# The first part of k0 loaded from ScalarE's queue, and two weight tiles folded before the splits

### Which function is being tuned?

```python
# _L0_cond_ref: a modulated projection
ys = y * scale                                   # scale = 1 / sqrt(256)
d = rsqrt(einsum('bi,io->bo', ys * ys, weight * weight) + EPS)
h = einsum('bsi,io->bso', x * ys[:, None, :], weight) * d[:, None, :]
# _L0_ffn_ref: three layers with weights of +1 and -1, from bool matrices
h = concatenate([h, -h], axis=-1)                # 256 -> 512
h = relu(s0 * (h @ where(k0, 1, -1))) * 2        # 512 -> 1024
h = relu(s1 * (h @ where(k1, 1, -1))) * 2        # 1024 -> 1024
h = s2 * (h @ where(k2, 1, -1))                  # 1024 -> 256
out = x + h
```

### What does the change do?

The 128 KB load of k0's tiles 0 and 1 is issued by ScalarE, right after the small activation that loads its Sqrt table, and no longer by SyncE as its sixth load. VectorE folds tiles 0 and 1 right after `demod`, ahead of the first split.

```diff
@@ sync
             sp.dma_start(x_sb[:, 1, 1], x11).then_inc(x_in[1][1], 16)
-            for i, (a, z) in enumerate(K0_LOADS):
-                sp.dma_start(k0_sb[:, a:z], (k00, k01)[i]).then_inc(k0_in[i], 16)
+            sp.dma_start(k0_sb[:, SPLIT_M:KH], k01).then_inc(k0_in[1], 16)
             n = KH // K1_LOADS
@@ scalar
             act.activation(root[:, 0:1], idle[:, 0:1], ACT.Sqrt).then_inc(root_table, 1)
+            act.dma_start(k0_sb[:, 0:SPLIT_M], k00).then_inc(k0_in[0], 16)
             act.wait_ge(w_in, 16)
@@ vector
             dve.wait_ge(demod_made, 1)
-            split_proj(0, 0)
             fold(0)
             fold(1)
+            split_proj(0, 0)
             split_proj(0, 1)
```

### What did one profiled run look like?

One profiled execution on the slowest core, in us unless ns is written; L12 is line 12 of the kernel. 1 busy time (PEld: TensorE's weight loads), 2 busy tenths in 40 slices (PEclk: granted clock), 3 DMA queues, 4 the chain that ended last, 5 costly groups with the idle time before them and its releaser, 6 DMA issues.

```text
span 56.6 us, 687 instructions; the slowest of 8 cores (55.8 to 56.6 us)
## 1 busy us (share of the span) xinstructions
PE 53.0 (94%) x272; PEld 45.4 (80%) x272; DVE 18.8 (33%) x43; ACT 13.9 (25%) x26; POOL 13.0 (23%) x20
## 2 busy tenths in 40 slices
PE   4989999999999999999999999999999999999910
PEld 4968988998888888888888888888888888899900
DVE  0017059999986304004040040310402204052130
ACT  4514334557665003040040300402104012000000
POOL 2008000005999999940000000000000000000000
PEclk9999999999999999999999999999999999999999
DMA  0575989981000000000000000000000000003402
GB/s 0 119 245 129 224 231 262 327 292 38 0 0 0 0 0 0 0 0 0 0 0 0 0 0 0 0 0 0 12 0 0 0 0 0 0 0 123 144 11 93
DMA packets 2290, 3.18 MB, mean 56 GB/s; under 512 B 240, under 2 KB 1392, under 8 KB 2288
## 3 DMA queue, kind: packets, MB, share of 16 engines
q1 hardware_dynamic: 2288, 3.15, 19.1%
HBM read 2.63 MB, written 0.52 MB: 56 GB/s over the span
## 4 chain that ended last, share of the span: by engine, by line
PE 88%; DMA 6%; DVE 1%; issue 0%
PE bank L349 74%; PE bank L303 6%; DMA small_sb<-in_small_dram 6%; PE bank L311 3%; PE bank L337 3%; PE bank L299 1%; DVE y_sb L290 1%
## 5 line engine op out<-in xcount | busy, mean ns | idle before, releaser
L349 PE MATMUL bank<-h_hi,wt 128*128 128x512 f32 (+1 forms) x100 | 23.7, 372 | 0.0
L349 PE MATMUL bank<-h_lo,wt 128*128 128x512 f32 (+1 forms) x100 | 23.7, 372 | 0.0
L349 PEld LDWEIGHTS bank<-h_hi,wt 128*128 128x128 f32 x100 | 17.8, 188 | 3.3
L349 PEld LDWEIGHTS bank<-h_lo,wt 128*128 128x128 f32 x100 | 17.8, 188 | 3.3
L278 DVE SCALAR_TENSOR_TENSOR h_lo<-bank,h_hi 128x512 fp32r<-128x512 f32 x8 | 5.5, 692 | 23.5 <-ACT h_hi L213 23.5
L177 POOL TENSOR_SCALAR wt<-k_sb,twice_sign,minus_sign 128x1024 fp32r<-128x1024 uint8 x8 | 9.5, 1201 | 7.6 <-DVE wt L252 7.6
L213 ACT ACTIVATE h_hi<-bank 128x512 fp32r<-128x512 f32 x8 | 4.8, 598 | 24.2 <-PE bank L349 24.2
L274 DVE SCALAR_TENSOR_TENSOR h_lo<-bank,h_hi 128x512 fp32r<-128x512 f32 x8 | 5.2, 688 | 0.6 <-ACT h_hi L210 0.6
L210 ACT ACTIVATE h_hi<-bank 128x512 fp32r<-128x512 f32 x8 | 4.7, 599 | 2.8 <-PE bank L349 1.5
L296 PE MATMUL bank<-const-bfloat16-1.0 128*128 128x128 bf16 x28 | 3.1, 312 | 0.8 <-PEq L400 0.8
L303 PE MATMUL bank<-x_sb,w_mod 128*128 128x256 f32 x16 | 3.6, 379 | 0.0
(11 more groups left out here) (27 smaller groups left out, 11.4 us busy)
## 6 DMA issues: line engine op xcount, KB each, us to landing
k_sb<-in_k_dram SPq DMA_DIRECT2D x5, 256.0 KB, 7.4
x_sb<-in_x_dram SPq DMA_DIRECT2D x4, 128.0 KB, 4.4
k_sb<-in_k_dram SPq DMA_DIRECT2D x1, 384.0 KB, 6.1
small_sb<-in_small_dram SPq DMA_DIRECT2D x1, 259.5 KB, 3.3
out_dram<-y_sb SPq DMA_DIRECT2D x1, 256.0 KB, 2.2
out_dram<-y_sb SPq DMA_DIRECT2D x2, 128.0 KB, 1.7
k_sb<-in_k_dram SPq DMA_DIRECT2D x1, 128.0 KB, 4.7
```

The source lines that it names most:

```text
L349: mm = pe.matmul(sums, weights[kt], h[part][:, kt, a:z], start=(part == 0 and kt == 0), stop=(part == 1 and kt == kts - 1))
```

### What were the times without the change?

| what | value |
|---|---|
| time, median of 3 runs | 58.32 us (58.2 to 58.37) |
| the profiled execution: its own time | 58.42 us |
| the profiled execution: span of the slowest core | 56.6 us |
| spans of the eight cores | 55.8 to 56.6 us |
| TensorE (PE) busy | 53.0 us, 94% of the span |
| VectorE (DVE) / ScalarE (ACT) / GpSimd (POOL) busy | 18.8 / 13.9 / 13.0 us |
| granted TensorE clock, every core | 1.000 |

### Did it help?

The edit cost 3.5% of the run time.

The change makes the kernel slower: 60.45 us (the median of 60.09, 60.4, 60.5 and 64.97 us) against 58.27 us, ratio 1.0353 with a 95% interval of 1.0303 to 1.0403.

The account below looks back on a forecast made before the run. The prediction took TensorE as the bound, busy without a hole from 4.07 us. The change added zero on that path, leaving 58.32 us, set at 58.36 us for sharing of the DMA engines; range 58.1 to 58.75 us.

Parts of the forecast that it names:

- The sum on the path: TensorE's chain from 4.07 us on: the moved load and folds lie beside it, so the change adds zero.
- the load is issued near 2.2 us: 128 KB load on ScalarE: issued near 2.2 us, after the small activation, sooner than needed; before, issued near 3.1 us.
- the sharing of the DMA engines: Loads sharing the DMA engines: the reason for setting the time at 58.36 us rather than 58.32 us.
- The stated way to slower: Early 128 KB meets the small load's end; TensorE starts 0.3 us later, time 58.65 us; slower overall had chance 0.26.
- the folds' order is off the path: VectorE's two folds, ending 9.78 us before the projection's end at 10.10 us, run about 1 us sooner without moving the path.

### Why was the prediction wrong: the clock of the first matmuls?

Forecast was no change (58.36 us, 58.1 to 58.75); measured was 60.45 us against 58.27 us, ratio 1.0353 (1.0303 to 1.0403).

**The main cause.** The moved load holds up the small inputs (the projection's weights, y and the scales), which head all work. Until they come TensorE runs 28 wake-up matmuls on a constant tile. On some cores it now stands idle behind these while its clock is still at 1.2 GHz, and the clock stays there into the projection, until some 10 us on the core that set the profiled time. On the slowest core the small inputs took 3.90 in place of 3.35 us (0.55 us lost), and the projection 4.96 in place of 3.45 us (1.51 us lost): together 2.06 of the 2.1 us. The load moved alone gave a ratio of 1.0343. Eight wake-up matmuls taken from the kernel before, with no load moved, gave 1.0317, and the projection took 5.12 us on the slowest core. Eight added to the changed kernel brought it from 60.45 to 58.86 us (ratio 1.0088) with the load where the change put it, and the projection back to 3.46 us.

**The sum on the path was put at zero, with the projection's length taken over from before: this step failed.** That TensorE is busy from 4.07 us to the end in the kernel before was read rightly, and that the folds didn't delay it too. But the projection's 3.45 us was taken as a constant, and it grew to 4.96 us. It holds only at 2.4 GHz. In the kernel before, the wake-up work still ran at the low rate, 3.15 / 28 = 0.11 us a matmul, and the four matmuls behind it took 0.61 us on the slowest core (0.41 us where the clock was up). It is the work ahead that had the clock up by the time of the projection: with eight wake-up matmuls fewer it wasn't up in time on most cores. The trace of before held the warning. The same eight variance matmuls (L311) ran slowly on its slowest core and fast on two others, 1.99 us in all against 1.13 us, and on core 0 the first matmul of the projection itself was still a slow one. The lines are those of cores 1, 6 and 0 (minimum, median and maximum ns, first and last start in us):

```profile
L311 PE MATMUL bank<-ys,w x8: 361/421/550, 4.7 to 6.3; 128*128 128x128 f32 x8
L311 PE MATMUL bank<-ys,w x8: 273/273/347, 4.7 to 5.5; 128*128 128x128 f32 x8
L303 PE MATMUL bank<-x_sb,w_mod x16: 379/379/634, 5.9 to 9.5; 128*128 128x256 f32 x16
```

The Trainium skill, on the page TensorE: Matmul & The Clock Gate, Part 1: The HAM clock gate, states that the array's clock is at half rate by default and that activity releases it. The trace agrees as far as the two rates go, 0.216 us a projection matmul at the high one and 0.43 us for the first seven of the sixteen on the slow core. The page also puts the cost of the ramp below 1% of a typical span; measured here were 1.51 us of 58.7 us, 2.6%, on the core that sets the time, and the measurement decides.

**That the load is issued near 2.2 us, after the small activation: failed.** It was issued at 0.78 us, while the table load ahead of it in ScalarE's program ran until 2.00 us. Made to wait for the activation, it was issued at 2.24 us, and the ratio fell to 1.0135 (two executions, 58.78 and 59.56 us; two more, left out, took 59.75 and 60.17 us): the early issue looks like a part of the loss, and even at the moment that was forecast the load isn't free.

**That the sharing of the DMA engines is worth 0.04 us: mis-sized.** No row of the trace of before gave this term. On the slowest core the small inputs came 0.55 us later. With the load issued at 0.78 us (the change, and the change with longer wake-up work) the small inputs took 3.8 us or more on 8 of 16 cores, and 2.9 to 4.2 us in all. With it on SyncE (the kernel before, with the folds moved alone, and with shorter wake-up work) they took 2.6 to 3.5 us on all 24 cores. The Trainium skill, on the page DMA: Bandwidth & Descriptors, section Issuing engines are not separate DMA queues, states that DMAs of all engines run on the same 16 DMA engines and interleave; the longer landings, up to 4.2 in place of 3.5 us, agree.

**The stated way to slower began rightly and was too cheap.** It had the 128 KB meet the end of the small load, everything start 0.3 us later, and the time be 58.65 us; it had no term for the clock. The start was 0.55 us later on the slowest core, and some seven tenths of the loss came from what the clock made of it.

**That the folds' order is off the path: held.** Alone it gave 0.9977 (0.9906 to 1.0049), which doesn't exclude a gain of 0.9% or a loss of 0.5%. The folds did run earlier, at 8.58 in place of 9.03 us on a core that was 0.6 us late.

**The slowest core.** A pause doesn't hit every core. In the execution profiled after the change, one core with a pause of 0.81 us had its clock up when the small inputs came (first four matmuls in 0.41 us) and ended at 56.3 us; one with 0.77 us hadn't (0.61 us) and ended at 58.7 us. With eight cores and the slowest counted, one unlucky core is enough, and each of the three executions behind the ratio had at least one core above 58 us.

What decides which core is unlucky wasn't tried; the length of the pause alone doesn't. With eight wake-up matmuls fewer, a pause of 1.17 us was followed by a projection of 4.10 us on one core and a pause of 0.42 us by one of 5.33 us on another (stretches in the timeline; 3.62 us on the slowest core before). Two executions of the kernel before, left out of the comparisons, took 60.24 and 59.93 us, with cores at 57.8 to 58.5 us and a granted clock of 1.00; they weren't profiled, and whether the same thing happened there stays open.

### What carries over to other kernels?

A load that nothing waits for can still be in the way of the one that heads all work: before a transfer is moved earlier, ask which transfer it will run beside, and whether the engine that issues it really waits for the instruction ahead. Wake-up matmuls should last until the first data arrive, on the slowest core and not in the median, so whatever delays those data also calls for a longer wake-up; check by the rate of the first matmuls on each core. Here eight more of them took back most of the loss (ratio 1.0088 in place of 1.0353). And a load put behind others already queued may land far later than the same load took when it was early: 9.8 us against 4.1 us here.

### What did the runs show of the hardware?

- A DMA of ScalarE was issued at 0.78 us, although the table load and the activation ahead of it in its program ran from 0.72 to 2.2 us. Only a wait on the activation's semaphore held it, to 2.24 us.
- Behind a pause of 0.77 us between wake-up work and real work one core ran at 1.2 GHz for some 5 us more, until about 10 us, though TensorE was busy all that time. Another core, with a pause of 0.81 us, ran its first matmuls behind it at the full rate.
- The granted clock in the profile's rows read 1.00 in the stretches where the matmuls ran at half rate. The projection's own durations show it: 379 ns each on the slowest core before (first line), and on the slow core after the change from 379 to 634 ns (second line):

```profile
L303 PE MATMUL bank<-x_sb,w_mod x16: 379/379/381, 6.5 to 9.7; 128*128 128x256 f32 x16
L303 PE MATMUL bank<-x_sb,w_mod x16: 379/416/634, 7.1 to 11.8; 128*128 128x256 f32 x16
```

(minimum, median and maximum ns, first and last start in us).
